# A fused Flamingo-style block on one core: powers moved in GpSimd's queue, z's norm behind the sixth decay, the first gate products with the last states, scores with both sides together

**Profile.** The page is one execution under the profiler, slowest core; times in us unless marked ns, Lnnn a source line. Parts: engine busy times, 40 slices in busy tenths (PEclk is TensorE's granted clock), DMA queues, the critical chain, the costliest instruction groups (busy, mean ns, idle before and its releaser), DMA issues. The chain is left out here.

```text
span 424.0 us, 6291 instructions
## 1 busy us (share of the span) xinstructions
PE 339.2 (80%) x2216; PEld 271.8 (64%) x2216; DVE 319.5 (75%) x804; ACT 147.8 (35%) x258; POOL 102.9 (24%) x75
## 2 busy tenths in 40 slices
PE   5654688949984899588663697989978999999797
PEld 1213575637763686466442586878867889988696
DVE  3935879996999599979958379739993987698720
ACT  2558566235624654434324244201421114212200
POOL 5050196354445544545200600000000000000000
PEclk9865589977998699969795599999996999999989
DMA  8596044232323222222100001010200021002100
GB/s 223 193 377 235 2 137 136 96 103 73 120 78 113 64 102 99 99 100 82 42 1 0 2 0 39 2 39 0 64 16 22 2 62 26 11 0 62 39 2 25
DMA packets 21098, 30.62 MB, mean 72 GB/s; under 512 B 3097, under 2 KB 11377, under 8 KB 20817
## 3 DMA queue, kind: packets, MB, share of 16 engines
q1 hardware_dynamic: 17376, 25.11, 19.1%
q10 hardware_dynamic: 3456, 5.04, 3.5%
q0 software_dynamic: 240, 0.16, 0.2%
HBM read 25.97 MB, written 1.18 MB: 64 GB/s over the span
## 5 line engine op out<-in xcount | busy, mean ns | idle before, releaser
L348 POOL TENSOR_TENSOR sb_arena<-sb_du,sb_arena 128x1024 f32<-128x1024 f32 x32 | 75.2, 2357 | 76.7 <-DVE ps L720 71.5
L720 DVE TENSOR_TENSOR_SCAN ps<-ps,sb_arena 128x512 f32<-128x512 f32 x64 | 78.2, 1222 | 13.7 <-ACT ps L487 11.3
L1048 PE MATMUL ps<-sb_ident,sb_arena 128*128 128x128 f32 x256 | 46.0, 312 | 23.0 <-DVE sb_arena L732 22.9
L1180 PE MATMUL ps<-sb_e_up,sb_arena 128*128 128x256 f32 x256 | 57.1, 382 | 0.8 <-DVE sb_arena L811 0.8
L1160 PE MATMUL ps<-sb_arena,sb_e_down 128*128 128x256 f32 x256 | 56.0, 379 | 0.1
L487 ACT ACTIVATE ps<-sb_delta,sb_A 128x512 f32<-128x512 f32 x64 | 43.7, 687 | 35.0 <-DVE sb_arena L732 32.4
L1048 PEld LDWEIGHTS ps<-sb_ident,sb_arena 128*128 128x128 f32 x256 | 32.7, 157 | 35.7 <-DVE sb_arena L732 32.7
L1180 PEld LDWEIGHTS ps<-sb_e_up,sb_arena 128*128 128x128 f32 x256 | 48.1, 190 | 7.9 <-DVE sb_arena L811 1.0
L1160 PEld LDWEIGHTS ps<-sb_arena,sb_e_down 128*128 128x128 f32 x256 | 48.6, 190 | 6.9 <-ACT sb_du L570 0.3
L732 DVE TENSOR_TENSOR sb_arena<-ps,sb_arena 128x512 f32<-128x512 f32 x64 | 43.9, 686 | 2.6
L811 DVE TENSOR_TENSOR sb_arena<-sb_arena,ps 128x2048 f32<-128x2048 f32 x8 | 18.3, 2286 | 30.5 <-PE ps L1172 30.5
(11 more groups left out here) (141 smaller groups left out, 481.7 us busy)
## 6 DMA issues: line engine op xcount, KB each, us to landing
sb_arena<-bc_scratch SPq DMA_DIRECT2D x64, 256.0 KB, 3.4
sb_arena<-sb_arena SPq DMA_DIRECT2D x32, 96.0 KB, 2.2
sb_e_down<-e_downT ACTq DMA_DIRECT2D x1, 2048.0 KB, 9.3
sb_e_up<-e_up ACTq DMA_DIRECT2D x1, 2048.0 KB, 15.7
sb_x<-x SPq DMA_DIRECT2D x1, 1024.0 KB, 8.0
out<-sb_delta SPq DMA_DIRECT2D x8, 128.0 KB, 1.7
sb_gate_w<-gate_wT SPq DMA_DIRECT2D x1, 704.0 KB, 7.7
sb_up_w<-up_wT SPq DMA_DIRECT2D x1, 704.0 KB, 9.1
```

The costliest lines, as they stand in the source:

```text
L348: pool.tensor_tensor(dBu[:, slot], du[:, :, half * HT:half * HT + HT], bbc[:, slot, :].unsqueeze(1).to_broadcast([P, NC, HT]), ALU.mult).t ...
L720: dve.tensor_tensor_scan(h_ps[:, g % BANKS, :], h_ps[:, g % BANKS, :], dBu[:, g // NC % STATES, g % NC, :], 0.0, ALU.mult, ALU.add).then_i ...
L1048: last = pe.matmul(yT_ps[:, t // TB, t % TB, c * P:c * P + P], hc[:, g % SLOTS, t * P:t * P + P], ident[:, :], is_transpose=True, start=Fa ...
L1180: last = pe.matmul(out_ps[s], GT[:, r, s * P:s * P + P], e_up[:, r, :], start=(r == 0), stop=(r == ROWS - 1))
```

**Timings so far.**

- time, median of 3 runs: 426.33 us (426.18 to 427.79)
- the profiled execution's own time: 425.77 us
- its span: 424.0 us
- PE busy: 339.2 us (80%)
- DVE busy: 319.5 us (75%)
- ACT busy: 147.8 us (35%)
- POOL busy: 102.9 us (24%)
- PE and DVE busy, 40 to 230 us (of 190): 146.0 us and 162.1 us
- PE and DVE busy, 340 to 424 us (of 84): 78.6 us and 52.9 us

**Task.**

```python
def layernorm(x): return (x - mean(x)) / sqrt(var(x) + 1e-5)        # over 256 features

# x: (4, 256, 256), ctx: (4, 256, 128), float32
x = x + tanh(g_xattn[0]) * xattn0(layernorm(x), ctx)
x = x + tanh(g_ffn[0])   * ffn0(layernorm(x))
x = x + tanh(g_xattn[1]) * ssm(ctx, z=layernorm(x))
x = x + tanh(g_ffn[1])   * experts(layernorm(x))

def xattn0(xl, ctx):     # softmax((ctx Wq'+bq)(ctx Wk'+bk)') mixes the rows of xl
    ...
def ffn0(xl):            # 704 wide: (silu(xl gate_w' * gate_s) * (xl up_w' * up_s)) down_w' * down_s
    ...
def ssm(h, z):           # 256 channels, 16 states, 256 steps
    u = silu(conv4(h in_proj_w'))
    delta, Bm, Cm = ...  # from u
    state = state * exp(delta * A) + delta * u * Bm      # for every step
    y = sum_over_states(state * Cm) + D * u
    return y * silu(z)
def experts(x):          # 2048 experts, 4 heads, 8 of them chosen for each head
    q1, q2 = halves of (x Wq)                     # 64 wide each, one for each side of the keys
    sim1, sim2 = q1 keys1', q2 keys2'             # 128 keys for each head and side
    final_scores, final_indices = best 8 of the 64 sums of the best 8 of each side
    hidden = silu(x e_down[final_indices]') * relu(final_scores)
    return hidden e_up[final_indices]
```

**Modification.** In POOL's list, the power of batch `b+1`'s feed-forward norm stands one state's product earlier, and so does the power of batch `b`'s z norm. In ACT's list, z's norm of the batch before (`gate_x`) moves from behind a round's first decay to behind its decay 6, and at the end the silu of the first three batches' z comes ahead of the last batch's z norm. On DVE the last round's x2 sums stand one unit later, and behind the rounds batch 0 is gated, added and summed before the products of the other batches; only batches 2 and 3 wait for the last states. The saved half of y lies elsewhere in the arena, so the clearing of that part on POOL also waits for batches 0 and 1 to be gated. On PE the second feed-forward product of a round stands ahead of the addition of unit 8 instead of behind it, and the scores alternate between the two sides (rows 0 to 63 and rows 64 to 127 of the array, banks 5 and 6) head by head, where all four heads of one side came ahead of the other's.

```diff
--- before.py
+++ after.py
@@ -106,7 +106,7 @@
 
         sp_l = arena[:, 2 * T:4 * T].rearrange("p (c t) -> p c t", c=NC)
         sp_i = arena[:, 6 * T:8 * T].rearrange("p (c t) -> p c t", c=NC)
-        y_half = arena[:, 0:T].rearrange("p (b l e) -> p b l e", b=HB, l=TB)
+        y_half = arena[:, 8 * T:9 * T].rearrange("p (b l e) -> p b l e", b=HB, l=TB)
         dBu = arena[:, 4 * T:8 * T].rearrange("p (s c t) -> p s c t", s=STATES, c=NC)
         hc = arena[:, 10 * T:14 * T].rearrange("p (s t) -> p s t", s=SLOTS)
         bbc = arena[:, 14 * T:16 * T].rearrange("p (s t) -> p s t", s=STATES)
@@ -353,15 +353,18 @@
                 times_b(g)
             for b in range(B):
                 for n in range(NPB):
-                    if n == NPB - 2 and b < B - 1:
+                    if n == NPB - 3 and b < B - 1:
                         power((b + 1) * TB, TB, b * 2 + 3)
+                    if n == NPB - 1:
+                        power(b * TB, TB, b * 2 + (4 if b < B - 1 else 3))
                     if b * NPB + n + STATES < 2 * DS:
                         times_b(b * NPB + n + STATES)
-                power(b * TB, TB, b * 2 + (4 if b < B - 1 else 3))
 
             power(0, TB, 2 * B + 2)
             power(TB, NT - TB, 2 * B + 3)
             pool.wait_ge(y_added, B * UNITS)
+
+            pool.wait_ge(keys_step, 2 * HB + 1 + 2 * TB)
             pool.memset(arena[:, 8 * T:14 * T], 0.0).then_inc(xw_cleared, 1)
 
 
@@ -505,8 +508,6 @@
             for b in range(B):
                 more = b < B - 1
                 decay(b, 0)
-                if b:
-                    gate_x(b - 1, b * 2 + 2)
                 decay(b, 1)
                 if more:
                     normed(xl, (b + 1) * TB, 1, xl_ready)
@@ -527,6 +528,8 @@
                 decay(b, 6)
                 if more:
                     copy_xlT(b + 1)
+                if b:
+                    gate_x(b - 1, b * 2 + 2)
                 decay(b, 7)
                 gate(b, 4)
                 decay(b, 8)
@@ -548,10 +551,9 @@
                 if more:
                     copy_x2T(b + 1)
                 decay(b, 15)
-            gate_x(B - 1, 2 * B + 1)
-
             act.wait_ge(zT_ready, B - 1)
             act.activation(zT[:, 0:B - 1], zT[:, 0:B - 1], ACT.Silu).then_inc(sz_ready, 1)
+            gate_x(B - 1, 2 * B + 1)
             act.wait_ge(zT_ps, B)
             act.activation(zT[:, B - 1], mm_ps, ACT.Silu).then_inc(sz_ready, 1)
 
@@ -774,7 +776,7 @@
                     if k == 9 and more:
                         x1(b + 1)
                         attn.end()
-                    if k == 13:
+                    if k == (13 if more else 14):
                         x2(b)
                     times_c(b, k)
 
@@ -788,17 +790,18 @@
                 dve.scalar_tensor_tensor(tile(i * TB, TB), zT[:, i].rearrange("p l e -> p (l e)"), gains[:, 1:2],
                                          tile(i * TB, TB), ALU.mult, ALU.add).then_inc(keys_step, keys.one())
 
-            dve.wait_ge(zl_ready, NT)
+            def gated(i):
+                times_y(i)
+                x3(i, keys.now())
+
             dve.wait_ge(y_saved, HB)
-            dve.wait_ge(y_added, B * UNITS)
-            for i in range(B):
-                times_y(i)
-            x3(0, 1)
+            gated(0)
             dve.wait_ge(keys_step, keys.now())
             sums(keys, keys_step, 0, TB)
-            x3(1, 2)
-            for i in range(2, B):
-                x3(i, i + 1)
+            gated(1)
+            dve.wait_ge(y_added, B * UNITS)
+            for i in range(HB, B):
+                gated(i)
             dve.wait_ge(keys_step, keys.now())
             sums(keys, keys_step, TB, NT - TB)
             dve.wait_ge(keys_step, keys.now())
@@ -1099,8 +1102,8 @@
                 add_y(b, 7)
                 if more:
                     mix(b + 1)
+                down_x2(b)
                 add_y(b, 8)
-                down_x2(b)
                 add_y(b, 9)
                 if b:
                     if more:
@@ -1122,18 +1125,17 @@
             turn_z(B - 1)
 
             def scores(i, s):
-                for side in range(2):
-                    if s:
-
-                        pe.wait_ge(sim_ready, i * 2 * TB + side + 1)
-                    half = slice(side * DK, side * DK + DK)
-                    for h in range(H):
-                        if side == 0 and h % 2 == 0:
-
-                            pe.wait_ge(q_ready, i * 2 + h // 2 + 1)
+                if s:
+
+                    pe.wait_ge(sim_ready, i * 2 * TB + 2)
+                pe.wait_ge(q_ready, i * 2 + 2)
+                for h in range(H):
+                    for side in range(2):
+                        half = slice(side * DK, side * DK + DK)
                         last = pe.matmul(ps[:, 5 + side, h * NK:h * NK + NK], qTp[half, h, s * P:s * P + P],
                                          keysT[half, h, :], start=True, stop=True)
-                    last.then_inc(sim_ps, 1)
+                        if h == H - 1:
+                            last.then_inc(sim_ps, 1)
 
             def turn_xn(i):
                 pe.wait_ge(xn_ready, i * TB + TB)
```

**Estimate beforehand.** Up to the end of round 3, DVE's scans and C products set the pace, leaving its waits to win. Terms -7.6, -0.8, -3.1 and 0 sum to -11.5, 414.8 us, raised to 415.5 for returning waits; range 411 to 420.

**After the run.** The kernel now needs 3.2% less time.

The changed kernel takes 414.6 us (median of 4 runs, 410.79 to 415.74) against 427.06 us for the kernel before, measured beside it (426.18 to 428.38). The ratio is 0.968, with a 95% interval of 0.9645 to 0.9717. The profiled executions have spans of 413.5 and 424.0 us.

A forecast was written before the change was run, and what follows sets the result against it.

The forecast's parts named there:

- waits of the state rounds: State rounds: DVE's waits for a decay shrink, -7.6 us behind z's norm and -0.8 us in round 3, -8.4 in all.
- the order behind the rounds: After the last C product: one product, not four and a wait, stands before batch 0's add, -3.1 us.
- the scores: Alternating sides: first side 0.8 us later without overlap, both sooner with it; DVE or PE covers most of either, 0 us.
- -7.6 us for these waits: State rounds: with the power a place earlier, z's norm behind decay 6 finds its input ready; three DVE waits go, -7.6 us.
- such returns: Whole kernel: some removed waits come back as smaller ones, so 414.8 us was raised to 415.5.
- The wait in round 3: DVE's 3.66 us wait, read as ACT held at batch 2's z copy, mostly stays; PE swap gives -0.8 us, an estimate.
- The strongest way to the other side: Waits only move within ACT's list; seven score groups 0.8 us late cost 5.6 against 3.1 won: 428.8 us; slower, chance 0.02.

**Why the prediction held, and which terms were off.**

The prediction said 415.5 us, 411 to 420, from three terms: waits of the state rounds -8.4, the order behind the rounds -3.1, the scores 0. Measured were 414.6 us, 12.5 below the kernel before. By stages of the two traces the change took 6.6 us from the rounds, 3.3 from the way to the first key choice and 2.9 from the experts. The total is near the forecast in part by luck: the first term was 1.8 us too large and the last 2.9 too small, and 1.55 of these 2.9 are a granted clock that the prediction did not name.

**The main cause: three waits in the state rounds.** Before, the power for z's norm stood in GpSimd's list behind an input product that waits for a round's last scan. ScalarE waited up to 5.9 us for it right behind a round's first decay, with all further decays behind it in its list, and each time VectorE then waited 2.54 us for a decay: 7.6 us in three rounds. The prediction named this wait and its size, and it is gone in the changed kernel. Runs with one or both moves undone show what ends it. With z's norm behind the first decay again but the power early, the rounds took 167.8 us; with the power late again but the norm behind decay 6, 166.35; with both as changed, 166.3; with both undone, 174.2, and the three waits were back. So either move alone ends the waits, and the early powers add nothing once the norm stands behind decay 6. Whether the place in ScalarE's list is the better of the two by itself is not shown: of the 1.5 us between the two, 1.0 also appears in a kernel that keeps both moves (167.3 us in the rounds), and in both the granted clock ahead of the first gates (0.50 to 0.62) is lower than in the changed kernel (0.55 to 0.64). The prediction credited the pair without telling them apart.

**The step that was mis-sized: -7.6 us for these waits is gross.** VectorE comes 2.5 us earlier to the first gate of the next feed-forward, and TensorE has not made it yet: it sits behind the last additions of the round and runs at a granted clock of 0.55, near the 1.2 GHz level, after idle times of 3.66, 0.81 and 0.81 us ahead of the three additions before it. VectorE's waits for gates rose from 2.5 to 4.6 us, so the net is 7.6 - 2.1 = 5.5 us. In the two kernels with the lower clock just named these waits were 5.4 and 5.9 us. The prediction allowed 0.7 us in all for such returns.

**The wait in round 3.** The forecast was that most of it stays and 0.8 us go, with ScalarE held at the copy of batch 2's z. VectorE's wait fell from 3.66 to 2.79 us, 0.9 less, and ScalarE's at that copy from 7.5 to 6.6; with the 5.5 these are 6.4 of the 6.6 us of the rounds. The wait follows TensorE's second feed-forward product: where that product took 10.5 us at a granted clock of 0.56 and not 8.3 at 0.72, in the kernel with both moves undone, the wait was 4.98 us, 2.2 longer by the same 2.2. What the swap on TensorE does alone was not run. In that kernel, which has the swap with the old lists, the product started 1.5 us earlier than in the kernel before and ended 0.9 us later, because it took 10.5 us and not 8.1, so the size of the term came out right in the changed kernel, but the swap does not give it at every clock.

**Behind the rounds.** Forecast were 3.1 us, for three products and a wait for TensorE that no longer stand ahead of batch 0's norm. The stage shrank by 3.3 us although the scores cost 0.45 in it, and with VectorE's old order put back alone it took 20.25 us and not 16.70, so the order is worth 3.55 us. That leaves 3.34 - (3.55 - 0.45) = 0.24 us, whose cause was not looked for. It is less than the stage varies: with the same order and scores but both moves undone it took 16.17 us.

**The scores: the step that failed is the 0.** The prediction left open whether the two row halves overlap, and held that VectorE or TensorE would cover either case. They overlap: a group of 16 matmul records takes 1.16 us, and took 1.71. How much of that is weight loads and how much matmuls side by side, the traces do not tell apart. The prediction also held that with overlap both sides come sooner. The first does not: at the first tile the way to the key choice became 0.45 us longer, since both sides now end together and all heads wait for both copies of the queries. And the gain is not covered in the experts, where TensorE was 94% busy over the last 84 us before the change. With the new scores alone in the old kernel this stage fell from 177.6 to 174.7 us, and with the old scores in the new kernel it was 177.7; in time the first kernel took 424.5 us against 428.0, the second 418.3 against 414.6 for the full change in another set of runs. Net of the 0.45, the scores are worth 2.5 us in these traces, 1.55 of them by the clock of the last group of weight products. What the overlap wins by itself is steady: from the fifth group of scores to the last weight group it is 75.40 us in all six traces with the new scores and 77.59 in both with the old ones, 2.19 us less for four groups of 0.55. The overlap is what "TensorE: Matmul & The Clock Gate" of the Trainium skill describes in "The mechanism" of its part on packing small matmuls: matmuls and weight loads on different row groups run at the same time. The trace agrees that work of the two halves overlaps, with a factor of 1.71 / 1.16 = 1.47 for two halves.

**What stays open.** Of the 2.9 us in the experts, 1.55 are not the overlap itself but the clock in the last weight group, 96 bf16 matmuls: 2.96 us at the full granted clock and 4.51 where the stretch has 0.72, behind the same 2.55 us of idle time in both. Five of six traces with the new scores keep the clock there and one does not (4.31 us, experts 177.6). Whether the shorter scores bring this about or only shift the moment at which the clock falls was not settled. Nor was it looked into why the way from the first key choice to the fifth group of scores is longer with the new scores: 79.5 to 79.7 us in five traces and 81.3 in one, against 78.8 and 78.9 with the old. With one trace of each kernel, differences of about 1 us between stages can be clock alone.

**The strongest way to the other side**, that the waits only move within ScalarE's list and late scores cost 5.6 us, did not happen: the waits that came back are 2.1 us, and of late scores there is no more to see than the 0.45 us at the first tile and at most the 0.8 us up to the fifth group, against 2.19 won behind it.

**What to carry to other kernels.**

When an engine with spare time stalls the pacing one, look at the list of the engine that feeds it: a small operation queued behind a large one that waits for the pacing engine can hold the engine that reads it (here 5.9 us) and through it the pacing one (2.54 us each time), and moving either the small operation up or its reader down ended it; one of the two was enough. Count a removed wait net, by asking what the pacing engine will reach next and whether that is ready by then; here 2.1 of 7.6 us came back at once. Matmuls that use only half of the array's rows are worth alternating between the halves, with their results in different banks, where TensorE sets the pace: here that won 0.55 us for each group. And compare two traces by stage, with the granted clock beside each.

**What the runs showed of the hardware that I had not expected.**

Two streams of 64-row matmuls, alternating, took 1.16 us for 16 records where they took 1.71 one side after the other. And the granted clock made up a good part of what a small change of order moved: the same 24 matmul records of a feed-forward product took 8.3 us at a clock of 0.72 and 10.5 at 0.56, the same 96 bf16 matmuls 2.96 or 4.51. In the one trace of the kernel with both list moves undone the first of these added 2.2 us to the rounds beyond what its edit explains, and its experts, with a slow last weight group, took 2.9 us more than those of the other kernels with the same scores.
